# AdaLN attention with experts: batch 3's normalisation, the modulation rows and the first stores are placed elsewhere in the opening

## The diff under test

ScalarE, not VectorE, makes the four normalised tiles of batch 3 (from `shift1` = -mean * rstd). The four modulation-row products and their copies leave the stretch of the first 28 query products; they stand in batch 0's steps 1, 3, 5 and 7, in the banks of the key products, and GpSimd's use of them follows unit 0. Batch 0's stores are in another order, and two of the variance stores are issued by ScalarE's queue. VectorE makes the modulation columns ahead of the second weight's centring, and the moments of batch 2 and the norm of batch 1 later. TensorE has 14 more idle transposes between the first products, and its first products are in another order.

```diff
@@ back_work
+        ROW_STEPS = (1, 3, 5, 7)
...
+            if b == 0 and r in ROW_STEPS:
+                return "rows", ROW_STEPS.index(r)
@@ sync
-            for p in range(len(RUNS)):
-                sp.wait_ge(part0_ok[0], p + 1)
-                store_run(0, 0, p)
-                if p == 0:
-                    sp.wait_ge(part0_ok[1], 1)
-                    store_run(0, 1, 2)
+            sp.wait_ge(part0_ok[0], 1)
+            store_run(sp, 0, 0, 0)
+            sp.wait_ge(part0_ok[1], 1)
+            store_run(sp, 0, 1, 2)
+            sp.wait_ge(part0_ok[0], 2)
+            store_run(sp, 0, 0, 1)
+            sp.wait_ge(vpart0_ok, 1)
+            store_var_run(sp, 0, 0, 0)
+            store_var_run(sp, 0, 1, 2)
+            sp.wait_ge(part0_ok[0], 3)
+            store_run(sp, 0, 0, 2)
             sp.wait_ge(part0_ok[1], 2)
-            store_run(0, 1, 1)
+            store_run(sp, 0, 1, 1)
             sp.wait_ge(part0_ok[1], 3)
-            store_run(0, 1, 0)
-            for p in range(len(RUNS)):
-                sp.wait_ge(vpart0_ok, p + 1)
-                store_var_run(0, 0, p)
-                store_var_run(0, 1, len(RUNS) - 1 - p)
+            store_run(sp, 0, 1, 0)
+            sp.wait_ge(vpart0_ok, 2)
+            store_var_run(sp, 0, 0, 1)
+            sp.wait_ge(vpart0_ok, 3)
+            store_var_run(sp, 0, 0, 2)
@@ gpsimd (the gates, the scale and wo_ga, unchanged inside, become a function)
             pool.wait_ge(s_clear, 16 * (NEMPTY + NCLEAR))
-            for g in range(G - 1):
+            next_values(0, 0)
+            modulation()
+            for g in range(1, G - 1):
                 next_values(0, g)
@@ scalar
+            def normalise_last():
+                act.wait_ge(shift1_ok, 1)
+                for t in range(TB):
+                    tile = (B - 1) * TB + t
+                    last = nc.scalar.activation(xn[:, tile, :], x_sb[:, tile, :], ACT.Identity, bias=shift1[:, t:t + 1],
+                                                scale=rstd[:, tile:tile + 1])
+                last.then_inc(xn_act, 1)
...
-                if b + 1 <= EARLY:
-                    modulate(b + 1)
+                    if (b, i) == (1, 0):
+                        act.wait_ge(vpart0_ok, 2)
+                        store_var_run(act, 0, 1, 1)
+                        act.wait_ge(vpart0_ok, 3)
+                        store_var_run(act, 0, 1, 0)
                 if b == 0:
                     act.wait_ge(var_mm, 1)
...
+                if b + 1 <= EARLY:
+                    modulate(b + 1)
+                if b == 0:
                     act.wait_ge(rest0_ok[1], 1)
...
+                if b == B - 2:
+                    normalise_last()
...
-            for b in range(B):
-                mod_rows(b)
...
+                            elif r == 1 and b == 0 and now in ROW_STEPS:
+                                mod_rows(ROW_STEPS.index(now))
@@ vector
-            norm1(0)
-            centre(1, wk_sb, wk_c)
...
+            norm1(0)
             mod_columns(0)
+            centre(1, wk_sb, wk_c)
             moments1(1)
-            moments1(2)
-            norm1(1)
...
+            norm1(1)
             last_part(0)
             rest(1, K_BANK)
...
+            moments1(2)
             moments1(3)
             norm1(2)
             evacuate(1)
-            norm1(3)
+            dve.wait_ge(rstd_ok, B)
+            nc.vector.scalar_tensor_tensor(shift1[:, :], mv[:, NT - TB:NT, 0], -1.0, rstd[:, NT - TB:NT], ALU.mult, ALU.mult
+                                           ).then_inc(shift1_ok, 1)
@@ tensor
             mod_columns(0)
+            stay_warm(4, SPARE_BANK)
             project(0)
+            stay_warm(4, SPARE_BANK)
             query_key(0)
+            stay_warm(2, SPARE_BANK)
+            variances(0)
             project(1)
-            variances(0)
             value(0)
             query_key(1)
-            project(2)
             value(1)
             variances(1)
-            query_key(2)
+            stay_warm(4, SPARE_BANK)
+            project(2)
+            query_key(2, (0,))
...
+                if n == 2:
+                    query_key(2, (1,))
+                elif n == 3:
                     value(2)
...
-                elif n == 16:
-                    pe.wait_ge(q_ok, B - 1)
-                    mod_rows(0)
                 elif n == 18:
-                    pe.wait_ge(modc_ok, 2)
-                    mod_rows(1)
-                elif n == 19:
                     pe.wait_ge(var_ok, B - 1)
                     pe.wait_ge(ident_b_ok, 1)
                     pe.wait_ge(v_ok, B)
                     maxima(0)
-                elif n == 21:
-                    mod_rows(2)
-                elif n == 23:
-                    mod_rows(3)
...
+                        elif b == 0 and now in ROW_STEPS:
+                            mod_rows(ROW_STEPS.index(now))
```

More of the change, by code:

```diff
@@ L129, in adaln_moe_program @@
         root = sb("root", [P, NT])
+        shift1 = sb("shift1", [P, TB])
         hT = sb("hT", [P, 2, S])
@@ L222, in mod_bank @@
             return 3 if j == 0 else 2
-        def row_bank(b):
-            return 1 + b % 2
         PV_BANK, MISC_BANK, SECOND_BANK, SPARE_BANK = 6, 7, 4, 5
@@ L334, in adaln_moe_program @@
         xn2_ok, xn2_act, shift2_ok = (sem(n) for n in ("xn2_ok", "xn2_act", "shift2_ok"))
+        xn_act, shift1_ok = sem("xn_act"), sem("shift1_ok")
         top_ok, topi_ok, chosen_ok, gap_ok, gexp_ok, den_ok, w1_ok, w2_ok, mask_ok, count_ok, carry_ok = (
@@ L363, in back_read @@
                 return mpart_ok, i + 1
+            if kind == "rows":
+                return modr_ok, i + 1
             return (attnT_ok if kind == "attnT" else h2T_ok), i + 1
@@ L388, in columns, with store_run, store_var_run @@
             return ps[:, work_bank(kind, job), t0 * width:t1 * width]
+        def store_run(q, b, which, i):
+            stack = (q_stack, k_stack)[which]
+            c0, n = RUNS[i]
+            rows = stack[b, 0:VAR0, :].rearrange("(c d) (h s) -> (d h) c s", d=D, s=S)
+            part = qk_part[:, b, :, which, :]
+            src = part[:, i:i + 1, :].broadcast_to([P, n, S]) if which == 0 else part[:, 0:n, :]
+            q.dma_start(rows[:, c0:c0 + n, :], src).then_inc(s_store[b], 16)
+        def store_var_run(q, b, which, i):
+            stack = (q_stack, k_stack)[which]
+            c0, n = RUNS[i]
+            rows = stack[b, VAR0:QK_ROWS, :].rearrange("c (h s) -> h c s", s=S)
+            part = var_part[which * KVAR:which * KVAR + H, b, :, :]
+            src = part[:, i:i + 1, :].broadcast_to([H, n, S]) if which == 0 else part[:, 0:n, :]
+            q.dma_start(rows[:, c0:c0 + n, :], src).then_inc(s_store[b], 16)
         block = ctx.enter_context(nc.Block())
@@ L407, in _ @@
             sp.dma_start(rb[:, :], router_b.rearrange("(o n) -> o n", o=1).broadcast_to([P, NE])).then_inc(s_rw, 16)
[L410 to L426, removed]
             def store(b):
@@ L432, in store @@
                     for i in range(len(RUNS)):
-                        store_run(b, which, i)
-                        store_var_run(b, which, i)
+                        store_run(sp, b, which, i)
+                        store_var_run(sp, b, which, i)
             def load(b, g):
@@ L583, in _ @@
             nc.gpsimd.memset(carry_b[:, :], 0.0).then_inc(consts_ok, 1)
[L585 to L598, removed]
             split(2)
@@ L652, in next_values, with modulation @@
                 v_operand(b + 1, g)
+            def modulation():
+                gates = mod_row[:, :, 0:4:3, :]
+                pool.wait_ge(modr_ok, B)
+                link(nc.gpsimd.tensor_scalar(gate_sgn, gates, 0.0, 2.0, ALU.is_ge, ALU.mult))
+                link(nc.gpsimd.tensor_scalar_add(gate_sgn, gate_sgn, -1.0))
+                link(nc.gpsimd.tensor_tensor(gate_abs, gate_sgn, gates, ALU.mult))
+                link(nc.gpsimd.tensor_scalar_max(gate_abs, gate_abs, GATE_MIN))
+                nc.gpsimd.tensor_tensor(gates, gate_sgn, gate_abs, ALU.mult).then_inc(gates_ok, 1)
+                nc.gpsimd.tensor_scalar_add(mod_row[:, :, 2, :], mod_row[:, :, 2, :], 1.0).then_inc(scale2_ok, 1)
+                pool.wait_ge(gates_ok, 1)
+                pool.wait_ge(s_wo, 16)
+                nc.gpsimd.tensor_tensor(wo_ga[:, :, :], wo_sb[:, None, :].broadcast_to([P, B, E]), mod_row[:, :, 0, :],
+                                        ALU.mult).then_inc(woga_ok, 1)
             pool.wait_ge(s_clear, 16 * (NEMPTY + NCLEAR))
-            for g in range(G - 1):
+            next_values(0, 0)
+            modulation()
+            for g in range(1, G - 1):
                 next_values(0, g)
@@ L700, in mod_rows @@
                 act.wait_ge(modr_mm, b + 1)
-                nc.scalar.activation(mod_row[:, b, :, :], ps[:, row_bank(b), :].rearrange("p (j e) -> p j e", e=E),
```

(45 more changed lines are left out.)

## The program it belongs to

```python
# x (4, 512, 128); 16 heads of 8; 8 experts, two per token; all float32
mod = (silu(c) @ wmod).reshape(4, 6, 1, 128)
sa, ca, ga, sb, cb, gb = (mod[:, i] for i in range(6))
ga, gb = sign(ga) * max(|ga|, 0.25), sign(gb) * max(|gb|, 0.25)
h = layernorm(x) * (1 + ca) + sa
q, k, v = split_heads(h @ Wq), split_heads(h @ Wk), split_heads(h @ Wv)
scores = (q - mean(q)) @ (k - mean(k)).T / 8 + outer(var(q), var(k)) / 8
x = x + ga * (merge(softmax(scores) @ v) @ Wo)
h = layernorm(x) * (1 + cb) + sb
x = x + gb * experts(h)          # router, capacity 256 per expert, gated products
```

## Where the time went without the edit

| | before |
|---|---|
| time, median of 3 runs | 312.55 us (311.84 to 318.03) |
| the profiled execution's own time | 311.32 us |
| span of its profile | 309.5 us |
| TensorE, VectorE, ScalarE, GpSimd busy | 82%, 77%, 57%, 41% |
| granted TensorE clock, first eight of 40 slices, in tenths | 9 5 9 8 7 9 9 9 |
| chain that ended last: VectorE, TensorE, issue, GpSimd | 33%, 31%, 9%, 8% |

### One profiled run, no edit

How to read it: one execution, slowest core, us unless ns; L and a number is a source line. 1 busy time by engine, 2 the same in 40 slices (tenths; PEclk the granted TensorE clock), 3 DMA queues, 4 the chain that set the end, 5 groups by cost and what they waited for, 6 DMA issues and landing times.

```text
span 309.5 us, 5182 instructions
## 1 busy us (share of the span) xinstructions
PE 254.3 (82%) x1622; PEld 109.7 (35%) x1622; DVE 237.1 (77%) x639; ACT 177.7 (57%) x355; POOL 128.0 (41%) x151
## 2 busy tenths in 40 slices
PE   7768796987888898999998999999988697999300
PEld 6333231211221232322232322232316597788200
DVE  4976798999999999999999999999322550254146
ACT  2354253786888779687778777878893220233000
POOL 7224855999003923004603103704007854076600
PEclk9598799899999999999999999999999979999855
DMA  7254200066711351012363352500000001411185
GB/s 203 62 187 140 91 0 1 11 220 237 295 58 59 117 174 58 3 57 80 123 199 89 110 184 72 176 2 1 3 1 20 8 9 22 127 42 43 47 247 159
DMA packets 30074, 28.93 MB, mean 93 GB/s; under 512 B 5023, under 2 KB 24926, under 8 KB 29792
## 3 DMA queue, kind: packets, MB, share of 16 engines
q1 hardware_dynamic: 25712, 25.12, 25.4%
q0 software_dynamic: 1536, 2.05, 2.0%
q10 hardware_dynamic: 2800, 1.44, 1.6%
HBM read 15.12 MB, written 14.52 MB: 96 GB/s over the span
## 4 chain that ended last, share of the span: by engine, by line
DVE 33%; PE 31%; issue 9%; POOL 8%; DMA 7%; ACT 7%; SPq 4%; POOLq 0%; ACTq 0%; DVEq 0%
DVE neg_max L961 18%; PE ps L1452 9%; PE ps L1440 7%; ACT probs L804 5%; POOL choice_rows L681 4%; POOL slot_rows L644 3%; PE ps L1429 3%; DVE xn L896 2%; PE ps L1371 2%; PE ps L1350 2%; DMA q_op<-max_part 1%; PE ps L1334 1%; DMA qk<-choice_rows 1%; SPq L426 1%; DMA x_sb<-in_L_attn_x 1%
## 5 line engine op out<-in xcount | busy, mean ns | idle before, releaser
L961 DVE TENSOR_REDUCE neg_max<-ps 128x1 f32<-128x512 f32 x256 | 159.2, 684 | 4.7 <-PE ps L1429 4.3
L804 ACT ACTIVATE probs<-ps 128x512 f32<-128x512 f32 x256 | 136.8, 601 | 37.3 <-PE ps L1440 37.0
L1440 PE MATMUL ps<-q_op,k_op 56*128 56x512 bf16 x256 | 78.3, 386 | 12.7 <-ACT probs L804 7.9
L1429 PE MATMUL ps<-k_op,q_op 54*128 54x512 bf16 x256 | 82.2, 390 | 3.6 <-DVE neg_max L961 3.1
L1452 PE MATMUL ps<-probs,v_op 128*32 128x512 f32 x512 | 68.7, 609 | 2.1 <-ACT probs L804 2.1
L1440 PEld LDWEIGHTS ps<-q_op,k_op 56*128 56x128 bf16 x256 | 18.8, 94 | 88.9 <-ACT probs L804 75.2
L644 POOL DMA_INDIRECT slot_rows<-routed,dest x32 | 31.7, 991 | 43.0 <-DVE dest L1132 34.5
L1429 PEld LDWEIGHTS ps<-k_op,q_op 54*128 54x128 bf16 x256 | 19.5, 93 | 27.7 <-DVE neg_max L961 24.6
L1381 PE MATMUL ps<-ident 128*128 128x128 f32 x191 | 26.3, 300 | 3.1 <-POOL ident L518 1.6
L541 POOL COPY v_op<-v_raw 128x128 f32<-128x128 f32 x16 | 4.5, 291 | 53.1 <-PE ps L1452 46.9
L1381 PEld LDWEIGHTS ps<-ident 128*128 128x128 f32 x191 | 24.4, 155 | 4.2 <-issue 2.6
(11 more groups left out here) (168 smaller groups left out, 301.1 us busy)
## 6 DMA issues: line engine op xcount, KB each, us to landing
q_op<-q_stack SPq DMA_DIRECT2D x32, 108.0 KB
k_op<-k_stack SPq DMA_DIRECT2D x32, 108.0 KB
choice_rows<-sq SPq DMA_DIRECT2D x2, 1024.0 KB, 7.2
q_stack<-qk_part SPq DMA_DIRECT2D x4, 384.0 KB, 2.5
k_stack<-qk_part SPq DMA_DIRECT2D x4, 384.0 KB, 2.5
slot_rows<-xn SPq DMA_DIRECT2D x2, 528.0 KB, 3.8
probs<-slot_rows SPq DMA_DIRECT2D x4, 264.0 KB, 4.0
x_sb<-in_L_attn_x SPq DMA_DIRECT2D x4, 256.0 KB, 5.0
```

Of the source, the lines that this page charges most:

```text
L804: nc.scalar.activation(probs[:, t % 2, h, :], ps[:, back_bank("key", n), :], ACT.Exp).then_inc(exp_ok, 1)
L961: nc.vector.tensor_reduce(out=neg_max[:, n // QT % 2, col:col + 1], in_=ps[:, front_bank("query", n), :], axis=AX.X, op=ALU.max, negate=Tr ...
L1429: mm(ps[:, front_bank("query", n), :], q_op[rows, u % G, h % HS, t * P:(t + 1) * P], k_op[rows, u % G, h % HS, :], start=True, stop=True). ...
L1440: mm(ps[:, back_bank("key", n), :], k_op[rows, g, h % HS, t * P:(t + 1) * P], q_op[rows, g, h % HS, :], start=True, stop=True).then_inc(ke ...
```

## Timing with the edit

The edit cost 0.78% of the run time.

The changed kernel takes 313.16 us (median of 20 runs), the kernel before 310.94 us (20 runs); the ratio is 1.0078, with a 95% interval of 1.0047 to 1.011. It is slower by a little, not faster. One of the changed kernel's 20 runs took 752.45 us, for a reason that nothing here shows; the median does not hang on it. The profiled execution took 312.63 us, its span is 310.6 us.

What follows compares the result with a forecast made beforehand. Bound by two starts: VectorE's first row maximum, and the first key product's wait for transposed maxima. 6 + 1.5 - 2 = 5.5, perhaps 1 more, so about 6.5 us off 312.55: 306.0 us, range 301.5 to 311.0.

Steps and rivals of the forecast that it cites:

- First start: Opening, VectorE's first row maximum: ScalarE normalising batch 3 and earlier loads bring it from near 31.8 to near 26, 6 us sooner.
- Second start: First key product, waiting for the transposed maxima: about 3 us of wait behind the row copies goes, counted as 1.5 us.
- Four row products at 0.5 us each: Batch 0's steps: four row products of 1.12 us and four ScalarE copies enter, charged 0.5 us each, 2 us given back.
- The way to 314 us: Strongest slower case: clock falls despite transposes, half-speed transposes precede first products, row products stop steps 1.7 us each, stores gain nothing.
- The gates on GpSimd only move: GpSimd's gate work, placed later by the change: claimed to move only, with no cost entered in the sum.
- Perhaps 1 us more from a smoother first batch: First batch: perhaps 1 us more gained because it already runs smoother, on top of the 5.5 us sum.

## Looking back

### Why the prediction was wrong

It forecast 306.0 us, 6.5 us faster. The changed kernel takes 313.16 us against 310.94, a ratio of 1.0078 (1.0047 to 1.011). A head start came, of about the size foreseen; what eats it was not foreseen.

**The main cause.** Two side effects of the new place of the modulation rows use up the head start: TensorE's clock falls to half where the rows used to be, and GpSimd's gates, which follow the rows, hold VectorE up. In the trace the first of ScalarE's 256 exponentials comes 6.83 us sooner than before, the 65th comes 0.51 us later, and the last 0.50 us later. With both side effects mended (idle transposes behind the last leading query products, GpSimd's gates in pieces of 128 columns) the loss from the first exponential to the last is 2.11 us instead of 7.33, the last exponential is 3.04 us sooner than before, and the ratio is 0.9896 (0.9836 to 0.9956). With the transposes alone the ratio is 1.0 (0.9956 to 1.0043), with the pieces alone 0.9991 (0.9926 to 1.0056).

**First start: right in time, but not carried on in full.** The first row maximum was put near 26 us; it came at 26.48, 5.3 us sooner. Batch 3's normalisation left VectorE, batch 0's query product fell from 2.07 to 1.13 us, and the last small store left at 18.34 instead of 21.47. The step from there to the end of the attention stage was taken from a later stretch, in which VectorE is busy 24.76 of 25 us. It does not hold in the opening: from 28 to 36 us VectorE is busy 5.14 of 8 us in the changed kernel, as it waits for score products behind batch 2's products at half clock. When the sixteen maxima of the first unit are split into two bfloat16 parts, 4.2 us of the 5.3 are left (39.80 us instead of 43.99).

**Second start: right in kind, mis-sized; the sum agrees by luck.** The copy of the transposed maxima stood behind the four row copies; its removal from there was to bring 1.5 us on top. The copy now starts 0.04 us behind the transposes instead of 3.28. The first key product, which then stands behind the leading query products in TensorE's order, comes at 45.56 instead of 52.65, 7.1 us sooner: 2.9 more than the 4.2 of the maxima. So the first part was smaller and the second larger than forecast, and that the 6.83 us of the first exponential look like 5.3 + 1.5 is chance. With the rows, their copies and the gates put back into the opening it came only 1.37 us sooner.

**Four row products at 0.5 us each: mis-sized.** The four products in batch 0's steps were charged 2 us in all. Where they stand, 5.57 us were lost: 3.47 in the stretch up to the ninth exponential, with the first of them, and 1.05 each for the next two; the fourth shows no loss of its own. The reason for the 3.47 is the clock: without the row products TensorE had only one query product of 0.39 us every 0.60 us or so from 41 to 44 us (2.18 of 3.41 us busy up to the fall), the granted clock fell to its half level at 44.2 and stayed there for 10.2 us, and the row product took 2.07 us. With the transposes in that stretch the clock did not fall, the product took 1.12 us, and the same stretch lost 0.28 us; the first exponential came 1.45 us later for it, which leaves a net gain of 1.74 us at the ninth. With the clock held, then, the products cost 2.38 us (0.28 + 1.05 + 1.05), near the 2 charged. The prediction feared the half clock, but at the first products of the opening. There it was held up to 23.7 us, and then it was at half until 30.6, over the first score products; the costlier fall came where the change had taken work from TensorE. The way to 314 us that the prediction named is near the measured time, but the stores did gain and the later steps lost 1.05 us for a product and not 1.7.

**"The gates on GpSimd only move": wrong.** This term was put at nothing. The gates moved from 50 to 67 us to 80 to 97 us, and there a GpSimd product of 2.36 us held a VectorE subtraction of 0.17 us for 2.24 us. The maxima came late, TensorE idled 1.38 us for a free bank to write to, and its clock was at half for 3.4 us more. Between the 57th and the 65th exponential this cost 2.79 us; with the gates in pieces it cost nothing there, though 0.9 us went later, part of it to a wait of the same kind. The sign was in the profile of before: VectorE's normalisation of batch 3, four tiles in 4.74 us where batch 0's took 1.11, ran beside three GpSimd operations that covered 27.33 to 31.75 us, and the prediction read its length as VectorE's own. The Trainium skill, page "SBUF — State Buffer", section "Who interferes with whom", says that a VectorE instruction with two inputs in SBUF contends with a GpSimd instruction that reads SBUF, and that the second one to start waits for the whole of the first. The trace agrees for the subtraction: 89.22 us for the end of the one, 89.19 for the other.

**"Perhaps 1 us more from a smoother first batch": wrong.** Within the first batch, from the first exponential to the 65th, the changed kernel loses 7.34 us.

What stays open: the profiled execution is only 1.1 us longer in span than the one of before, while the medians differ by 2.2 us. Executions of one and the same kernel lie up to 11 us apart (307.05 to 318.03 us for the kernel before), so a single pair of traces gives the parts, and not their exact mean. Putting the rows back alone measured 0.9871 (0.9734 to 1.0008): faster than the changed kernel, whose interval lies above, but not shown to be faster than the kernel before. Why the clock falls at 23.7 us, and the 2.11 us that are lost with both mends, were not taken apart by an experiment.

### What to carry to other kernels

A head start has to be followed to the end: line up the n-th piece of work in both traces, and every place where the difference shrinks is a cost with an address. Before work is taken out of a stretch, ask whether it was what kept TensorE's clock up there; before work on GpSimd is moved, look for the short VectorE operations from SBUF to SBUF that it will meet, and cut it into pieces if one of them lies on the path; then look again, since in pieces it takes longer (4.02 us instead of 2.79 for one operation) and what follows it on GpSimd starts later. A VectorE operation that takes several times its usual length is the sign of such a meeting.

### What the runs showed of the hardware

- How long VectorE waited did not go with its own operation's size: 16 columns took 0.17 us alone, 2.24 us beside a GpSimd operation of 2.36 us, 0.17 to 0.44 us beside pieces of 128 columns. The row maxima, which read PSUM, kept 0.61 us beside the same gates (6.74 us for 11), and ScalarE normalised four tiles in 1.64 us, 29.88 to 31.52, while GpSimd was splitting batch 1.
- Two transposes of 0.44 us together behind each query product were enough to keep the clock at its upper level from 41 to 48 us, and cost the first exponential 1.45 us in return.
